# Norms on turned rows, the newest tap on ScalarE, and the whole substitution on VectorE in a two-layer attention and feed-forward kernel

## The diff under test

Per block of the first stage, ScalarE now writes the newest token's tap together with its copy out of the bank, and VectorE adds three taps in place of four. The sums of squares, equal over 32 partitions, are turned in 32 x 32 blocks by VectorE, so that root and reciprocal run on 32 elements per partition, and then turned back. TensorE may begin the next sums of squares after the first turn. Twelve scatters in place of 24 precede the first spread of keys. VectorE makes the substitution of all four heads, and GpSimd none. The first four experts' weights are asked for before the wait on the shared expert, each block's turned keys go out first, and the last tile's output is computed after the scan's first product. In the second layer ScalarE applies the batch norm in place of VectorE. Hunks that only remove lines made idle by these are cut.

```diff
@@ -31,7 +31,7 @@
 NTL = (2 * TOK + E * (TT - 1)) // TT
 NTH = TOK // TT
 EWN = 4
-SCAT0 = 24
+SCAT0 = 12
 NTB = 19
 ONE_SLOT = NTB - 4
 ROUTED = 25
...
@@ -229,6 +229,7 @@
         cacc = RF[:, 6 * CW:6 * CW + 6 * L].rearrange("p (r s l) -> p r s l", r=2, s=3)
 
         rn = RW[:, 3072:4096]
+        nrm = lntmp[:, 0, 0:2 * L // C]
         sq = RW[:, 1024:3072].rearrange("p (r l) -> p r l", r=2)
 
         KX = RP[:, 0:2 * L].rearrange("p (r n c) -> p r n c", r=2, n=4)
...
@@ -274,7 +275,7 @@
         xr = RW[:, 17 * L:18 * L].rearrange("p (q d) -> p q d", q=TPB)
         sgt = RP[:, 0:L].rearrange("p (q d) -> p q d", q=TPB)
 
-        CONVC = 2 * 12
+        CONVC = 2 * 9
         ACCC = 2 * TPB
         FIRS = [("s", 0), ("l", 0), ("s", 1), ("l", 1), ("s", 2)] + [("l", k) for k in range(2, 31)]
         FB = 13
...
@@ -628,6 +628,11 @@
 
             act.wait_ge(S("at_o"), NT + CREDIT)
 
+            def bn_apply(b, r):
+                act.wait_ge(S("bn_v"), NB + 4)
+                act.activation(xb[:, r, :], xT[:, seq(b)], ACT.Identity, scale=bnc[:, 2:3],
+                               bias=bnc[:, 3:4]).then_inc(S("xb_ready"), 1)
+
             def scores_in(b, q, r):
                 t = b * TPB + q
                 if not (isinstance(b, int) and t < 2):
...
@@ -654,6 +659,8 @@
                     act.activation(SG[:, h % RING, :], Z[:, h, :], ACT.Sigmoid).then_inc(S("sg_done"), 1)
                     if h == 3 and where != "first":
                         output(*preceding(b, q, r))
+                    if h == 5 and q == 1 and not final(b):
+                        bn_apply(b + 1, 1 - r)
                 if exists(b, q, 2):
                     scores_in(*following(*following(b, q, r)))
                 if not final(b):
...
@@ -777,8 +780,6 @@
 
             def tile(b, q, r, where):
                 t = b * TPB + q
-                if q == 1 and not final(b):
-                    bn_apply(b + 1, 1 - r)
                 dve.wait_ge(S("tk_done"), t + 1)
                 for h in range(PH):
                     k = t * PH + (h + 1)
...
@@ -855,6 +855,11 @@
                 sp.wait_ge(S("ye_ready"), j + 1)
                 sp.dma_start(ys_d[j * TT:(j + 1) * TT].rearrange("(q p) d -> p q d", p=P), yE[:, j % 2]).then_inc(S(f"ys_out{j % 2}"), 16)
 
+            def turned_out(b):
+                r = b % 2
+                sp.wait_ge(S("k_turned"), b + 1 + CREDIT)
+                sp.dma_start(klv_d[:, b * NCH:(b + 1) * NCH, 0, :], kt[:, r]).then_inc(S(f"cst_out{r}"), 16)
+
             def chunk_out(b):
                 r = b % 2
                 sp.wait_ge(S("gram_v"), (b + 1) * TPB + TPB)
...
@@ -862,19 +867,19 @@
                 sp.dma_start(gram_d[b * NCH:(b + 1) * NCH].rearrange("n h j i -> (h j) n i"),
                              cst[:, r, :, 0, :]).then_inc(S(f"cst_out{r}"), 16)
                 sp.dma_start(klv_d[:, b * NCH:(b + 1) * NCH, 1:3, :], cst[:, r, :, 1:3, :]).then_inc(S(f"cst_out{r}"), 16)
-                sp.wait_ge(S("k_turned"), b + 1 + CREDIT)
-                sp.dma_start(klv_d[:, b * NCH:(b + 1) * NCH, 0, :], kt[:, r]).then_inc(S(f"cst_out{r}"), 16)
             for b in range(NB):
                 if b == NB - 1:
                     sp.wait_ge(S("route"), ROUTED)
                     sp.wait_ge(S("scattered"), 16 * 2 * NT)
+                    for j in range(EWN):
+                        expert_of(j)
+                        weights_in(j)
                     sp.wait_ge(S("ya_mm"), NB + 1)
                     for j in range(EWN):
                         if j >= 2:
                             sp.wait_ge(S(f"ld_xg{j % 2}"), 16)
                         rows_in(j)
-                        expert_of(j)
-                        weights_in(j)
+                turned_out(b)
                 chunk_out(b)
             for r in range(2):
                 sp.wait_ge(S(f"cst_out{r}"), 24 * NB + 48)
...
@@ -975,20 +980,7 @@
             pool.memset(Vb[:, 1], 0.0).then_inc(S("scan_zero"), 1)
             pool.memset(Gb[1], 0.0).then_inc(S("scan_zero"), 1)
             pool.wait_ge(S("ld_att"), 16)
-            pool.wait_ge(S("beta_in"), 16)
-            substitute(pool, slice(0, HP), S("subst"), RP[:, 0:HP * 256], 0)
-            pool.wait_ge(S("inv_ready"), 2)
-            pool.dma_start(inv_d, att[:, :, :, :]).then_inc(S("inv_out"), 16)
-
             pool.memset(Gb[0], 0.0).then_inc(S("scan_zero"), 1)
-            pool.wait_ge(S("scan_zero"), 4)
-            pool.wait_ge(S("inv_out"), 16)
-            inv_n = inv_d.rearrange("(b n) h i j -> n h i b j", b=NB)
-            for n in range(2):
-                for h in range(H):
-                    pool.dma_start(Gb[n][h * C:(h + 1) * C, :, h * C:(h + 1) * C],
-                                   inv_n[n, h]).then_inc(S("inv_out"), 16)
-                pool.wait_ge(S("inv_out"), 16 + 64 * (n + 1))
 
             def keys_spread(n):
                 pool.wait_ge(S(f"ld_lv{n % 2}"), 16 * (n // 2 + 1))
...
@@ -1009,6 +1001,17 @@
                         pool.indirect_dma_start(yg[:, n, q, k, :], None, ys_d,
                                                 bass.IndirectOffsetOnAxis(ap=slot[:, col_:col_ + 1], axis=0)).then_inc(S(f"y_back{n % 4}"), 16)
             pool.wait_ge(S("ya_mm"), NB + 1)
+            pool.wait_ge(S("inv_ready"), 1)
+            pool.dma_start(inv_d, att[:, :, :, :]).then_inc(S("inv_out"), 16)
+            pool.wait_ge(S("scan_zero"), 4)
+            pool.wait_ge(S("inv_out"), 16)
+            inv_n = inv_d.rearrange("(b n) h i j -> n h i b j", b=NB)
+            for h in range(H):
+                pool.dma_start(Gb[0][h * C:(h + 1) * C, :, h * C:(h + 1) * C], inv_n[0, h]).then_inc(S("inv_out"), 16)
+            for h in range(H):
+                pool.dma_start(Gb[1][h * C:(h + 1) * C, :, h * C:(h + 1) * C], inv_n[1, h]).then_inc(S("inv_in1"), 16)
+            pool.wait_ge(S("inv_out"), 80)
+            pool.wait_ge(S("inv_in1"), 64)
             for n in range(NCH):
                 keys_spread(n)
             pool.wait_ge(S("ys_out0"), 16 * ((NTL + 1) // 2))
...
@@ -1122,7 +1125,8 @@
                 if 1 <= b <= NB:
                     if b == 1:
                         pe.wait_ge(S("route"), 11)
-                    pe.wait_ge(S("nrm_rt"), b + 1)
+                    if b >= 2:
+                        pe.wait_ge(S("nrm_rec"), 3 * (b - 2) + 1)
                     pe.wait_ge(S("nrm_sq"), b)
                     norm(b - 1, (b - 1) % 2, 0)
                     norm(b - 1, (b - 1) % 2, 1)
...
@@ -1131,7 +1135,7 @@
                 if 1 <= b <= NB:
                     shares_turn(b - 1)
                 if b >= 2:
-                    pe.wait_ge(S("nrm_rt"), min(b + 2, NB + CREDIT))
+                    pe.wait_ge(S("nrm_rec"), 3 * (min(b, NB) - 1) + 1)
                     products(b - 2, b % 2, 0)
                     products(b - 2, b % 2, 1)
                 if b < NB:
...
@@ -1188,15 +1192,16 @@
                 if j + 1 < NTB:
                     rows_turn(j + 1, pb[6])
                 tile_hidden(j, 2 * (j % 2))
-                if j > 0:
+                if j > 0 and j < NTB - 1:
                     tile_out(j - 1, pb[4])
-            tile_out(NTB - 1, pb[4])
 
 
             def step_m(n, r):
 
-                if n < 2:
-                    pe.wait_ge(S("inv_out"), 16 + 64 * (n + 1))
+                if n == 0:
+                    pe.wait_ge(S("inv_out"), 80)
+                elif n == 1:
+                    pe.wait_ge(S("inv_in1"), 64)
                 else:
                     pe.wait_ge(S(f"ld_g{r}"), 64 * (n // 2))
                 pe.wait_ge(S(f"ld_lv{r}"), 16 * (n // 2 + 1))
...
@@ -1247,8 +1252,9 @@
                         tile_hidden(j, 0)
                     elif j < NTL:
                         tile_out(j, pb[7])
-            pe.wait_ge(S("he_ready"), MB * NTB)
+            tile_out(NTB - 2, pb[4])
             step_m(0, 0)
+            tile_out(NTB - 1, pb[4])
             pe.wait_ge(S("xt_ready"), NTB)
             step_k(0, 0)
             step_v(0, 0)
...
@@ -1396,14 +1402,17 @@
                 act.activation(combT[0:E, :], pb[4][0:E, :], ACT.Copy).then_inc(S("ya_out"), 1)
 
             def conv_in(b, r):
-                act.wait_ge(S("conv_tap"), 12 * (b + 1))
+                act.wait_ge(S("conv_tap"), 9 * (b + 1))
+                if b >= 2:
+                    act.wait_ge(S("silu_done"), b - 1 + CREDIT)
                 for k in range(3):
                     act.wait_ge(S("conv_mm"), 3 * b + max(b - 2, 0) + (k + 1))
-                    op = act.activation(pads[:, r, k, 3:CW], pb[(2, 3, 6)[k]][:, :], ACT.Copy)
+                    act.activation(pads[:, r, k, 3:CW], pb[(2, 3, 6)[k]][:, :], ACT.Copy)
+                    op = act.activation(cacc[:, r, k, :], pb[(2, 3, 6)[k]][:, :], ACT.Copy, scale=col("cw", k * 4 + 3))
                 op.then_inc(S("conv_evac"), 1)
 
             def conv_out(b, r):
-                act.wait_ge(S("conv_tap"), 12 * (b + 1) + CONVC)
```

(60 more changed lines are left out.)

## The computation

```python
q = silu(causal_dwconv(xn @ W_q, conv_w_q))   # 4 taps per channel; k and v alike
q = q.reshape(b, l, H, 32)                     # H = 4 heads of 32
...
def _l2norm(x):
    return x * rsqrt(sum(x * x, -1, keepdims=True) + 1e-06)
def _delta_rule_chunkwise(q, k, v, beta, chunk=32):
    q = _l2norm(q); k = _l2norm(k); v = v * beta; kb = k * beta
    att = where(tri, 0.0, -(kb @ k.T))         # 32 x 32 per chunk and head
    for i in range(1, chunk):
        upd = einsum('bhnj,bhnjk->bhnk', att[..., i, :], att)
        att = att.at[..., i, :i].add(upd[..., :i])
    att = att + eye(chunk)
    u = att @ v; w = att @ kb
    # a scan over the chunks with the state S follows
...
# second layer, feed-forward part
xn = (x - mean) * rsqrt(var + EPS) * bn_gamma + bn_beta    # over all tokens
```

## Where the time went without the edit

| stretch of the trace, us | what runs | TensorE | VectorE | ScalarE | GpSimd | clock |
|---|---|---|---|---|---|---|
| 195 to 215 | first stage, inner block | 18.99 | 19.96 | 15.27 | 13.94 | 1.00 |
| 292 to 370 | substitution, expert tiles | 59.80 | 75.43 | 32.57 | 72.42 | 0.91 |
| 400 to 613 | scan, expert tiles | 195.85 | 200.29 | 60.22 | 34.36 | 0.92 |
| 925 to 1471 | second layer's picks | 417.50 | 507.61 | 395.49 | 494.26 | 0.90 |

### Profiler output for the unedited kernel

One profiled execution on the slowest core, in us unless ns is written; L12 is line 12 of the kernel. 1 busy time (PEld: TensorE's weight loads), 2 busy tenths in 40 slices (PEclk: granted clock), 3 DMA queues, 4 the chain that ended last, 5 costly groups with the idle time before them and its releaser, 6 DMA issues.

```text
span 1471.6 us, 21887 instructions
## 1 busy us (share of the span) xinstructions
PE 1166.6 (79%) x6730; PEld 923.5 (63%) x6730; DVE 1213.0 (82%) x2326; ACT 810.3 (55%) x1164; POOL 838.8 (57%) x549
## 2 busy tenths in 40 slices
PE   3967998678798889988865888778877778778863
PEld 2435666567698888755544565566666667666663
DVE  5395998699699999977765455899999999999995
ACT  2575684234232222355544444787767777777753
POOL 0057562299321111277730002899989999999994
PEclk9987897689689999988867999999989989999986
DMA  7002332746644444111120000000000000000001
GB/s 250 4 33 59 83 79 53 207 118 170 182 107 108 111 112 99 31 40 42 50 93 1 1 0 1 1 1 1 1 1 0 0 1 0 0 0 1 1 1 57
DMA packets 176385, 77.17 MB, mean 52 GB/s; under 512 B 111389, under 2 KB 166566, under 8 KB 175910
## 3 DMA queue, kind: packets, MB, share of 16 engines
q1 hardware_dynamic: 171802, 65.39, 17.5%
q0 software_dynamic: 4496, 10.76, 2.4%
HBM read 49.04 MB, written 27.07 MB: 52 GB/s over the span
## 4 chain that ended last, share of the span: by engine, by line
DVE 34%; PE 31%; issue 11%; POOL 11%; ACT 7%; DMA 2%; SPq 1%; DVEq 1%; ACTq 0%; POOLq 0%
DVE RF L1843 10%; DVE RW L786 7%; PE bank L552 5%; ACT bank L654 4%; POOL xs_d L955 3%; PE bank L539 3%; DVE RP L758 3%; PE bank L1280 3%; DVE RP L755 2%; POOL RA L323 2%; POOL RP L319 2%; PE bank L529 2%; PE bank L482 2%; DVE RP L764 2%; PE bank L1297 1%
## 5 line engine op out<-in xcount | busy, mean ns | idle before, releaser
L440 POOL TENSOR_TENSOR RW<-RW 128x1024 f32<-128x1024 f32 x256 | 495.0, 1970 | 174.8 <-ACT RW L636 142.7
L786 DVE SCALAR_TENSOR_TENSOR RW<-RW,RP,bank 128x1024 f32<-128x1024 f32 x256 | 313.4, 1277 | 25.1 <-ACT bank L654 24.7
L654 ACT ACTIVATE bank<-RW 128x1024 f32<-128x1024 f32 x256 | 260.3, 1026 | 62.9 <-DVE RW L786 50.5
L552 PEld LDWEIGHTS bank<-con,RW 128*128 128x128 f32 x2048 | 243.4, 148 | 69.0 <-issue 36.7
L552 PE MATMUL bank<-con,RW 128*128 128x128 f32 x2048 | 268.4, 285 | 20.2 <-DVE RW L786 16.4
L1843 DVE SCALAR_TENSOR_TENSOR RF<-RV,small,RF 128x512 f32<-128x512 f32 x208 | 182.3, 877 | 6.3
L539 PE MATMUL bank<-RK 128*128 128x128 f32 x512 | 87.7, 341 | 87.8 <-DVE RK L774 87.8
L539 PEld LDWEIGHTS bank<-RK 128*128 128x128 f32 x512 | 80.5, 247 | 111.8 <-issue 84.1
L997 POOL TENSOR_TENSOR RW<-RH,con 128x1024 f32<-128x1024 f32 x16 | 39.3, 2461 | 161.6 <-PE bank L1226 157.6
L1009 POOL DMA_INDIRECT RK<-ys_d,slot x64 | 70.9, 1108 | 53.2 <-DMA ys_d<-RH 29.0
L1173 PE MATMUL bank<-RH,RW 128*128 128x256 f32 x312 | 88.0, 432 | 13.5 <-issue 13.5
(11 more groups left out here) (265 smaller groups left out, 2328.4 us busy)
## 6 DMA issues: line engine op xcount, KB each, us to landing
RW<-in_w SPq DMA_DIRECT2D x78, 256.0 KB, 3.0
xs_d<-RS SPq DMA_DIRECT2D x1, 4992.0 KB, 17.5
RH<-xs_d SPq DMA_DIRECT2D x39, 128.0 KB, 3.0
ys_d<-RH SPq DMA_DIRECT2D x39, 128.0 KB, 2.9
klv_d<-RA SPq DMA_DIRECT2D x8, 512.0 KB, 5.9
RH<-klv_d SPq DMA_DIRECT2D x16, 256.0 KB, 3.5
RA<-in_x SPq DMA_DIRECT2D x4, 512.0 KB, 6.0
gram_d<-RA SPq DMA_DIRECT2D x8, 256.0 KB, 3.5
```

What stands on the lines that cost most here:

```text
L440: pool.tensor_tensor(Z[:, h].rearrange("p (i j) -> p i j", i=NK), sim[:, q % 2, h, 0, :].unsqueeze(2).to_broadcast([P, NK, NK]), sim[:, q ...
L552: mm = pe.matmul(pb[2 + e // 4][:, (e % 4) * P:(e % 4 + 1) * P], Z[:, h, e * P:(e + 1) * P], ident, start=(h == 0 and e % 4 == 0), stop=(h ...
L654: act.activation(SG[:, h % RING, :], Z[:, h, :], ACT.Sigmoid).then_inc(S("sg_done"), 1)
L786: dve.scalar_tensor_tensor(Z[:, h, :], Z[:, h, :], t8[:, q % 2, h, 7:8], SG[:, h % RING, :], ALU.is_ge, ALU.mult).then_inc(S("mk_done"), 1)
```

## Measured

The kernel now needs 3.3% less time.

The median fell from 1467.78 to 1418.99 us (four runs each, of the kernel before from 1465.45 to 1475.61 us, of the changed kernel from 1415.88 to 1425.85 us). The ratio is 0.9665, with a 95% interval of 0.9612 to 0.9718. The profiled execution took 1415.88 us, with a span of 1414.0 us against 1471.6 us and a mean granted clock of 0.908 against 0.885.

A forecast was written before the change was run, and what follows sets the result against it. The prediction took VectorE as full in the first stage, with TensorE close behind. Gains of 27 + 13 + 3 = 43 us, less 2 us held back for a lower clock, gave 1426 us, range 1408 to 1447 us.

The forecast's parts named there:

- 27 us from the first stage: First stage, eight blocks of 512 tokens: 9 us from shorter blocks, 15 us from fewer scatters, 3 us from the reload's wait.
- the way to the scan: From the substitution to the scan's taps: 9 us from the substitution and some 4 us more, together 13 us.
- the picks: Last stage: seven normalizations of 1.7 us leave VectorE, but GpSimd is as full there, so 3 us gained.
- a block of 20 us: First stage: period falls from some 21.5 to 20 us, not 15; 1.5 us for each of six blocks, 9 us.
- The 2 us that I held back for a lower clock: Whole kernel: 2 us taken off the 43 us sum of gains in case the clock falls.
- behind VectorE another engine's unchanged work is the bound: First stage: TensorE's work, ScalarE's table loads and GpSimd's copies stay, so the period is 20 us, not 15.
- the start of the stage: Before the first spread of keys: twelve fewer scatters, about 1.3 us each, bring the first products 15 us forward.
- The shorter wait for the reload: First stage: the wait of 4.86 us for the reload may lose 3 us.
- a shorter substitution: VectorE alone on four heads, without GpSimd slowing it: an estimated 62 us, 9 us less.
- a hidden round trip of the inverse through memory: After the substitution: it hides behind 28 us of filter taps, and the scan gains some 4 us more.
- The rival: Substitution: strided operands cost the 3 ns per element; four heads take about 130 us, kernel 1495 us; chance of slower 0.05.

## Review

### Why the kernel became faster, and where the prediction was right or wrong

The forecast was 1426 us, made of 27 us from the first stage, 13 us from the way to the scan and 3 us from the picks. The kernel took 1418.99 us: faster, within the forecast's range, and by 49 us in place of 42. Read from marks in one trace each, the three parts gave 38.5, 11.7 and 6.5 us.

**The main cause** is the first stage, and in it the turned norms (the sums of squares turned, so that root and reciprocal run on 1/32 of the elements, and turned back). On 128x1024 elements the reciprocal took 6.53 us of VectorE per block, and VectorE was the engine without idle time in a block of 21.7 us. On turned rows it takes 0.33 us and 2.7 us of turns. With root and reciprocal over all 1024 elements again, and the waits and the order that belong to them, the block takes 21.0 us in place of 17.7, the substitution starts 16.3 us later, and the kernel takes 1431.99 us. VectorE gains from this in two ways. It has 3.5 us less to do, and in the inner blocks its taps no longer run beside GpSimd's spreads of keys: with the full reciprocal back 12 of 38 taps took 1.75 to 3.33 us, where the median tap takes 0.74 us. How much of the 3.3 us per block each of the two gives was not separated. The other parts undone alone delayed the substitution by 9.7 us (12 more scatters first), 7.5 us (the tap back on VectorE) and 3.3 us (the old order of issues). These four sum to 36.8 us of the 38.5 us that this stage gained, though shares taken one by one need not add up.

**The step that failed: a block of 20 us.** The forecast held that the work of TensorE, ScalarE and GpSimd stays, and expected a block of 20 us from it, having seen TensorE busy for 30 of 30 us at a clock of 0.77. TensorE allows 17.7 us: the granted clock is 1.00 in every inner block. The five blocks that follow the second one's first spread took 21.7 us each before and 17.3 us after, 21.6 us in all, where I had 1.5 us each and 9 us in all. The trace of before had the right number: in the block from 200.4 to 222.4 us, at a clock of 1.00, TensorE was busy for 17.88 us. The 2 us that I held back for a lower clock had the wrong sign, as the mean granted clock rose from 0.885 to 0.908. In the kernel with the old order of issues, eight matmuls behind a wait of 11.16 us took 3.62 us, and the same eight a tile later 1.89 us. The Trainium skill's page "TensorE: Matmul & The Clock Gate", section "What's actually happening", says that "the default state is throttled, and activity releases the throttle"; these durations agree.

**Right: behind VectorE another engine's unchanged work is the bound.** It is TensorE's. VectorE's busy time fell to 12.7 us of 17.7. With the tap back on VectorE its work rose by 3.1 us and the block by 0.4 us only.

**Right in size: the start of the stage.** I had 15 us for twelve fewer scatters. The first spread came 17.5 us earlier, the second block's 13.2 us. With 24 scatters the first spread was 15.9 us later again, of which 10.3 us were left at the third block and 9.7 us at the substitution. So 15 us was too much as a net term: part of an earlier start is lost while TensorE, busy for all of the 23.2 us between the first spreads of the first two blocks, catches up. The shorter wait for the reload, forecast at 3 us, measured 3.2 us (4.86 to 1.68 us), and with the old order of issues it was 4.85 us again.

**Right in size by luck, wrong in its reason: the way to the scan.** I had 13 us, 9 of them from a shorter substitution and 4 from a hidden round trip of the inverse through memory, and nothing from the new order of issues. The way became 11.7 us shorter. For four heads on VectorE alone I had 62 us and measured 62.2 us. The rival, that the strided operands cost 3 ns per element and not GpSimd, is out: 960 elements take 1.16 us alone, and 480 take 1.38 to 1.45 us beside GpSimd. The Trainium skill's page "SBUF — State Buffer", section "Who interferes with whom", has it that a VectorE instruction with two inputs in this memory contends with a GpSimd instruction that reads it; the durations agree. But splitting the substitution again cost the scan's start 4.9 us, and the kernel nothing measurable (1417.19 us). The old order of issues alone cost 8.4 us on the same way and gave a kernel of 1427.34 us.

The gain lies behind the experts' tiles, not in them. Counted from the substitution's start, TensorE ended the 19 tiles at 90.7 us before, at 95.2 us after and at 95.7 us with the old order. From there to the scan's first taps it was 25.1 us before, 8.9 us after and 16.8 us with the old order. Before, the scan's first products took 3.6 us each at a granted clock of 0.50, and TensorE waited 5.30 us for keys that GpSimd spreads only behind the inverse's loads. After, they took 1.9 us each at 1.00, without that wait. With the old order the last tile's output waited 2.02 us, against 0.29 us in the changed kernel, where the scan's first product runs ahead of it, and the clock fell behind that wait. Four reorderings were undone together there: which of them keeps the clock up was not tested, and nothing shows that the earlier loads of weights shortened the tiles.

**Not settled: the picks.** I had 3 us for seven operations of 1.7 us off VectorE. The two traces differ by 6.5 us in this stretch; with the batch norm back on VectorE it took 556.4 us against 553.6 us. The other runs scatter by 7 us there.

**The bound on all of this.** Two runs that changed nothing ahead of the substitution started it 1.6 us from the changed kernel, so the delays of 16.3, 9.7 and 7.5 us there are clear, and that of 3.3 us is less so. What they are worth at the end is not. From the scan's first taps to the picks no run changed the work, and that stretch took between 498 and 514 us; the changed kernel's own runs span 10 us. In ratios to the kernel before, 0.9665 (0.9612 to 0.9718) stands against 0.9729 (0.9696 to 0.9763) with the full reciprocal back, the largest difference of the six, and even these intervals overlap a little. The tap's 7.5 us at the substitution's start were not to be found in the time (1417.5 us).

### What to carry to other kernels

Where a value is equal over 32 partitions, turn it, work on 1/32 of the elements, and turn it back: for a reciprocal of 1024 elements that is 3.0 us in place of 6.5 us. It counts while VectorE is the full engine, here for 3.3 us of a block, until TensorE became the bound. When the binding engine is relieved, take the next engine's work from a stretch at its full clock, and its busy time at a lower clock as an upper bound only. Where two chains meet, measure the slack of each before crediting a shortening of one, and look at the clock of what runs behind their meeting.

### What the runs showed of the hardware that was not expected

TensorE kept a granted clock of 1.00 through 70 us of first-stage blocks once it had no pauses, where the same work had run at 0.72 to 1.00 with pauses. The busy time that the profile gives for it was 17.9 to 21.8 us in the four inner blocks before, and 17.7 us after, with the same matmuls.

VectorE's tap of 512 elements has no fixed cost. Alone it took 0.74 us. Where a pair of GpSimd's spreads fell on it, it took 1.76 us or 3.3 us: with the full reciprocal back the tap that began at 146.80 us took 3.33 us, and GpSimd's spreads ran from 147.08 to 149.58 us. Such long taps were 12 of 38 there, 6 of 29 with the tap put back, and 1 of 42 in the changed kernel. Their share makes the whole difference between the means of 1.19, 0.95 and 0.80 us. Moving the reciprocal thus also changed what the taps ran beside.
